# LSTM set-up: the low halves of Wx move from VectorE to TensorE and ScalarE, one high block to GpSimd

### What is the reference?

```python
# x (16, 512, 512), h0 = cond_1024 (16, 512), Wx and Wh (512, 2048), b (2048,), all f32
xW = jnp.einsum('ntd,dg->ntg', x, Wx) + b
def step(carry, xw_t):
    prev_h, prev_c = carry
    a = xw_t + prev_h @ Wh
    i = jax.nn.sigmoid(a[:, :H])
    f = jax.nn.sigmoid(a[:, H:2 * H])
    o = jax.nn.sigmoid(a[:, 2 * H:3 * H])
    g = jnp.tanh(a[:, 3 * H:])
    next_c = f * prev_c + i * g
    next_h = o * jnp.tanh(next_c)
    return (next_h, next_c), next_h
_, hs = jax.lax.scan(step, (h0, zeros), jnp.swapaxes(xW, 0, 1))
return x + jnp.swapaxes(hs, 0, 1)
```

### Which lines change?

TensorE multiplies the f32 blocks 0 to 2 of Wx with a scaled unit matrix and adds the high half times minus the unit matrix, half a block (`k`) at a time, into one of three pairs of PSUM banks. ScalarE copies each half block out as f16 (`take_low`). GpSimd makes the high half of block 3 of Wx and VectorE its low half. Wh's first high block comes right after the scale of Wh on ScalarE. The search of the largest x comes after the scale of Wx, the halving of the bias and the high half of h0 go to ScalarE, the matmuls that opened the accumulators are left out, and the low part of the second quarter of x is made at the end of step 0. The input part of the first pair takes the blocks in the order 0, 1, 3, 2.

```diff
+PE_LOW = 3
...
+        wx_units = [sb(f"wx_unit{k}", [128, 128], F32) for k in range(2)]
...
-        x_acc = [psum(f"x_acc{i}", [128, NG, GL], F32) for i in range(2)]
-        wx_sums = acc[1][:, 1, 0:4]
-        wh_sums = acc[0][:, 1, 0:4]
+        x_accs = psum("x_accs", [128, 2, NG, GL], F32)
+        x_acc = [x_accs[:, i] for i in range(2)]
         mailbox = [psum(f"mailbox{n}", [128, 512], F32) for n in range(NG)]
         preact = [mailbox[n][:, 0:96].rearrange("p (k b) -> p k b", b=B) for n in range(NG)]
         cell = [mailbox[n][:, 128:128 + 2 * B] for n in range(NG)]
+        wx_sums = mailbox[0][:, 256:260]
         x_sums = mailbox[1][:, 256:257]
+        wh_sums = mailbox[0][:, 260:264]
+        rooms = [acc[p][:].rearrange("p b (q g) -> p b q g", g=GL) for p in range(2)]
+        rooms.append(x_accs[:].rearrange("p b n g -> p b n g"))
+        room_of = (0, 1, 2, 0, 1, 0)
+        room_free = (0, 0, 0, 1, 2, 4)
...
+            pool.wait_ge(units_ready, 2)
+            for cols, scale in ((slice(0, 64), scale_bits[:, 0:1].bitcast(F32)), (slice(64, GL), half_scale[:, 0:1])):
+                pool.tensor_scalar(w_high["wx"][:, C - 1, :, cols], w32["wx"][:, C - 1, :, cols], scale, None, ALU.mult)\
+                    .then_inc(wx_last_high, 1)
...
-            act.wait_ge(wx_scale_ready, 1)
-            for c in range(C):
-                high_of_w("wx", 0, c, wx_high_done)
             def high_of_x(chunk, q):
                 two = slice(QUARTER // 2 * q, QUARTER // 2 * (q + 1))
                 act.activation(x_halves[:, two, :, 0, :], x_ring[chunk % 2][:, two, :].rearrange("p t (c b) -> p t c b", b=2 * B),
...
 
             rescale = [act.alloc_register(f"rescale{p}") for p in range(2)]
             b_scale = [act.alloc_register(f"b_scale{p}") for p in range(2)]
+            def place_bias(pair):
+                act.activation(x_acc[pair % 2], b_rows[:], ACT.Copy, scale=b_scale[2 * pair // CHUNK % 2]).then_inc(bias_placed, 1)
+
+            def fill(t):
+                act.activation(acc[t % 2][:, :, 0:GL], x_acc[t // 2 % 2], ACT.Copy, scale=step_mask[:, t % 2:t % 2 + 1])\
+                    .then_inc(acc_filled, 1)
+
+            def take_low(k):
+                c, n = divmod(k, NG)
+                act.wait_ge(low_placed, k + 1)
+                act.activation(w_low["wx"][:, c, n * Q:(n + 1) * Q].rearrange("p (b q) g -> p b q g", q=2), rooms[room_of[k]], ACT.Copy)\
+                    .then_inc(wx_low_done, 1)
+
+            act.wait_ge(wx_scale_ready, 1)
+            high_of_w("wx", 0, 0, wx_high_done)
+            high_of_w("wx", 0, 1, wx_high_done)
+            take_low(0)
+            high_of_w("wx", 0, 2, wx_high_done)
+            take_low(1)
+            take_low(2)
+            take_low(3)
+            act.wait_ge(b_loaded, 16)
+            act.activation(b_rows[:, :, 64:GL], b_rows[:, :, 64:GL], ACT.Copy, scale=0.5).then_inc(b_ready, 1)
             act.wait_ge(wh_scale_ready, 1)
             high_of_w("wh", 1, 0, wh_high_done)
+            take_low(4)
             act.wait_ge(x_loaded[0], 16)
             act.wait_ge(x_scale_ready, 1)
             high_of_x(0, 0)
-            high_of_w("wh", 1, 1, wh_high_done)
-            high_of_x(0, 1)
-            high_of_w("wh", 1, 2, wh_high_done)
-            high_of_w("wh", 1, 3, wh_high_done)
+            act.wait_ge(zeroed, 6)
+            act.activation(h_halves[1][:, :, 1, :], h0_feat[:], ACT.Copy, scale=scales[0][:, 2:3]).then_inc(h_high_ready, NG)
             act.reg_load(rescale[0], inverses[0][0:1, 3:4])
             act.reg_load(b_scale[0], scales[0][0:1, 3:4].bitcast(I32))
-
-            def place_bias(pair):
-                act.activation(x_acc[pair % 2][:], b_rows[:], ACT.Copy, scale=b_scale[2 * pair // CHUNK % 2]).then_inc(bias_placed, 1)
-
-            def fill(t):
-                act.activation(acc[t % 2][:, :, 0:GL], x_acc[t // 2 % 2][:], ACT.Copy, scale=step_mask[:, t % 2:t % 2 + 1])\
-                    .then_inc(acc_filled, 1)
-
             act.wait_ge(b_ready, 1)
-            act.wait_ge(acc_opened, 2 * NG + 2)
+            act.wait_ge(wx_low_done, 3)
             place_bias(0)
             place_bias(1)
+            high_of_w("wh", 1, 1, wh_high_done)
+            take_low(5)
+            high_of_w("wh", 1, 2, wh_high_done)
+            high_of_x(0, 1)
             act.wait_ge(mask_ready, 2 * Q)
             act.wait_ge(x_summed, 1)
+            act.wait_ge(wx_low_done, 2 * PE_LOW)
             fill(0)
+            high_of_w("wh", 1, 3, wh_high_done)
...
+            def place_low(k):
+                c, n = divmod(k, NG)
+                room = rooms[room_of[k]]
+                if room_free[k] > 0:
+                    pe.wait_ge(wx_low_done, room_free[k])
+                for unit, cols in enumerate((slice(0, 64), slice(64, GL))):
+                    for b in range(2):
+                        q = n * Q + 2 * b
+                        pe.matmul(room[:, b, :, cols], wx_units[unit][:], w32["wx"][:, c, q:q + 2, cols], start=unit == 0, stop=False,
+                                  skip_group_check=True)
+                pe.wait_ge(wx_high_done, c + 1)
+                for b in range(2):
+                    q = n * Q + 2 * b
+                    last = pe.matmul(room[:, b], minus_unit[:], w_high["wx"][:, c, q:q + 2], start=False, stop=True, skip_group_check=True)
+                last.then_inc(low_placed, 1)
+
+            pe.wait_ge(minus_ready, 1)
+            pe.wait_ge(units_ready, 2)
+            for k in range(4):
+                place_low(k)
             pe.wait_ge(tops_ready, 2)
             pe.matmul(wh_sums[:, 1:3], ones[:], tops[:, 1:3], start=True, stop=True).then_inc(sums_ready, 1)
+            for k in range(4, 2 * PE_LOW):
+                place_low(k)
 
             def input_part(pair, of):
                 for c in of:
...
                                          start=False, stop=c == C - 1, skip_group_check=True)
                 return last
 
-            pe.wait_ge(wx_low_done, C)
             pe.wait_ge(zeroed, 6)
-            for p in range(2):
-                for n in range(NG):
-                    for j in range(Q):
-                        opened = pe.matmul(acc[p][32 * j:32 * j + 32, n, 0:GL], h_halves[0][:, 0, 0:2], w_high["wx"][:, 0, j],
-                                           start=True, stop=False, skip_group_check=True)
-                    opened.then_inc(acc_opened, 1)
-            for i in range(2):
-                for j in range(Q):
-                    opened = pe.matmul(x_acc[i][32 * j:32 * j + 32], h_halves[0][:, 0, 0:2],
-                                       w_high["wx"][:, 0].rearrange("p (n q) g -> p q n g", q=Q)[:, j],
-                                       start=True, stop=False, skip_group_check=True)
-                opened.then_inc(acc_opened, 1)
             pe.wait_ge(x_ready, 1)
             pe.wait_ge(bias_placed, 1)
-            input_part(0, (0, 1, 2, 3)).then_inc(x_summed, 1)
+            pe.wait_ge(wx_low_done, 4)
+            input_part(0, (0, 1))
+            pe.wait_ge(wx_last_low, 1)
+            input_part(0, (3,))
+            pe.wait_ge(wx_low_done, 2 * PE_LOW)
+            input_part(0, (2,)).then_inc(x_summed, 1)
             pe.wait_ge(bias_placed, 2)
             input_part(1, (0, 1))
             pe.wait_ge(acc_filled, 1)
...
                     if 2 * pair >= T:
                         pe.wait_ge(acc_filled, t + 2)
                     elif t % 2 == 1:
+                        if t == 1:
+                            pe.wait_ge(x_ready, 2)
...
+            dve.wait_ge(diagonal_ready, 1)
+            dve.tensor_scalar(minus_unit[:], diagonal[:], 0.0, -1.0, ALU.is_equal, ALU.mult).then_inc(minus_ready, 1)
             for c in range(C):
                 search_w("wx", 0, c)
             dve.wait_ge(dve_setup, count[0])
             dve.tensor_reduce(tops[:, 0:1], w_tops[:, 0], AX.X, ALU.max).then_inc(tops_ready, 1)
-            dve.wait_ge(x_loaded[0], 16)
-            dve.tensor_reduce(x_top[:], x_ring[0][:], AX.XY, ALU.max, apply_absolute_value=True).then_inc(x_top_ready, 1)
+            dve.wait_ge(h0_loaded, 16)
+            then(dve.tensor_reduce(tops[:, 2:3], h0_feat[:], AX.XY, ALU.max, apply_absolute_value=True))
             dve.wait_ge(sums_ready, 1)
             scale_of(wx_sums, 0, 1)
             dve.tensor_scalar(half_scale[:, 0:1], wx_scale, 0.5, None, ALU.mult).then_inc(wx_scale_ready, 1)
-            dve.wait_ge(h0_loaded, 16)
-            then(dve.tensor_reduce(tops[:, 2:3], h0_feat[:], AX.XY, ALU.max, apply_absolute_value=True))
+            dve.tensor_scalar(wx_units[0][:], diagonal[:], 0.0, wx_scale, ALU.is_equal, ALU.mult).then_inc(units_ready, 1)
             dve.wait_ge(wx_scale_ready, 1)
+            dve.tensor_scalar(wx_units[1][:], diagonal[:], 0.0, half_scale[:, 0:1], ALU.is_equal, ALU.mult).then_inc(units_ready, 1)
+            dve.wait_ge(x_loaded[0], 16)
```

(34 more changed lines are left out.)

### What does the profiler show before the change?

The page is one execution under the profiler, slowest core; times in us unless marked ns, Lnnn a source line. Parts: engine busy times, 40 slices in busy tenths (PEclk is TensorE's granted clock), DMA queues, the critical chain, the costliest instruction groups (busy, mean ns, idle before and its releaser), DMA issues.

```text
span 1854.4 us, 106048 instructions
## 1 busy us (share of the span) xinstructions
PE 1674.3 (90%) x45116; PEld 1065.3 (57%) x45116; DVE 1713.2 (92%) x9739; ACT 1011.4 (55%) x3985; POOL 539.3 (29%) x1560
## 2 busy tenths in 40 slices
PE   1999999999999999999999999999999999999997
PEld 0555555555555555555555555555555555555555
DVE  8999999999999999999999999999999999999998
ACT  4555555555555555555555555555555555555554
POOL 0222223322332222233223332222232233322222
PEclk9999999999999999999999999999999999999999
DMA  5000000000000000000000000000000000000000
GB/s 210 15 26 21 21 23 23 21 21 26 21 21 26 21 21 21 26 21 21 26 21 21 26 21 21 21 27 21 21 26 21 21 24 24 21 21 27 18 12 14
DMA packets 39067, 49.03 MB, mean 26 GB/s; under 512 B 4416, under 2 KB 36160, under 8 KB 38592
## 3 DMA queue, kind: packets, MB, share of 16 engines
q1 hardware_dynamic: 37152, 37.77, 6.3%
q10 hardware_dynamic: 1440, 4.49, 0.6%
HBM read 25.46 MB, written 16.78 MB: 23 GB/s over the span
## 4 chain that ended last, share of the span: by engine, by line
DVE 70%; PE 19%; ACT 7%; issue 3%; DMA 1%; ACTq 0%; DVEq 0%
DVE turned L510 22%; DVE mailbox L514 13%; PE acc L311 12%; DVE products L523 11%; ACT gates L260 7%; PE acc L317 7%; DVE h_halves L538 5%; DVE h_halves L547 3%; DVE gates L532 3%; DVE x_halves L493 3%; DVE out_ring L575 3%; DVE h_feat L542 3%; DVE x_tops L586 2%; DVE mailbox L528 2%; DMA wh<-in_wh 1%
## 5 line engine op out<-in xcount | busy, mean ns | idle before, releaser
L311 PE MATMUL acc<-wh_low,h_halves 128*32 128x256 f16 x16384 | 719.4, 274 | 135.6 <-DVE h_halves L538 133.8
L317 PE MATMUL acc<-wh_high,h_halves 128*32 128x256 f16 x16384 | 722.3, 275 | 0.0
L303 PE MATMUL x_acc<-wx_high,x_halves 128*32 128x512 f16 x8192 | 621.5, 380 | 1.1 <-ACT x_acc L234 1.1
L311 PEld LDWEIGHTS acc<-wh_low,h_halves 128*32 128x32 f16 x16384 | 390.5, 96 | 395.3 <-DVE h_halves L538 383.8
L260 ACT ACTIVATE gates<-mailbox 128x96 f32<-128x96 f32 x1024 | 257.1, 251 | 634.1 <-DVE mailbox L514 634.1
L510 DVE STREAM_TRANSPOSE turned<-acc 128x256 f32<-128x256 f32 x1024 | 458.9, 448 | 57.2 <-PE acc L317 51.4
L194 POOL TENSOR_SCALAR o_gate<-gates,scales 128x32 f32<-128x32 f32 x1024 | 372.7, 364 | 419.4 <-ACT gates L265 419.4
L186 POOL TENSOR_TENSOR o_preact<-turned 128x32 f32<-128x32 f32 x512 | 163.4, 319 | 892.0 <-DVE turned L510 892.0
L317 PEld LDWEIGHTS acc<-wh_high,h_halves 128*32 128x32 f16 x16384 | 343.6, 96 | 113.8
L303 PE MATMUL x_acc<-wx_low,x_halves 128*32 128x512 f16 x4096 | 399.2, 380 | 0.0
L237 ACT ACTIVATE acc<-x_acc,step_mask 128x512 f32<-128x512 f32 x512 | 334.8, 654 | 4.7 <-PE x_acc L303 4.7
(11 more groups left out here) (67 smaller groups left out, 696.5 us busy)
## 6 DMA issues: line engine op xcount, KB each, us to landing
out<-out_ring SPq DMA_DIRECT2D x128, 128.0 KB, 2.1
x_ring<-in_x SPq DMA_DIRECT2D x120, 128.0 KB, 2.9
wx<-in_wx ACTq DMA_DIRECT2D x4, 512.0 KB, 8.1
wx<-in_wx SPq DMA_DIRECT2D x4, 512.0 KB, 8.1
wh<-in_wh SPq DMA_DIRECT2D x4, 512.0 KB, 16.7
wh<-in_wh ACTq DMA_DIRECT2D x4, 512.0 KB, 17.1
x_ring<-in_x SPq DMA_DIRECT2D x2, 512.0 KB, 16.7
b_rows<-in_b ACTq DMA_DIRECT2D x1, 256.0 KB, 21.4
```

The source lines that it names most:

```text
L303: last = pe.matmul(x_acc[pair % 2][32 * j:32 * j + 32], x_halves[:, pair % (CHUNK // 2), c, half], w[:, c].rearrange("p (n q) g -> p q n g ...
L311: pe.matmul(acc[par][32 * j:32 * j + 32, n, 0:GL], h_halves[1 - par][:, c, 0:2], w_low["wh"][:, c, n * Q + j], start=False, stop=False, sk ...
L317: last = pe.matmul(acc[par][32 * j:32 * j + 32, n, 0:GL], h_halves[1 - par][:, c, 1:3], w_high["wh"][:, c, n * Q + j], start=False, stop=c ...
```

### How long did it take before?

| | before |
|---|---|
| median of 3 runs | 1856.46 us (1856.39 to 1856.46) |
| the profiled execution | 1856.47 us, span 1854.4 us |
| VectorE (DVE) busy | 1713.2 us, 92% |
| TensorE (PE) busy | 1674.3 us, 90% |
| ScalarE (ACT) busy | 1011.4 us, 55% |
| GpSimd (POOL) busy | 539.3 us, 29% |
| the chain that ended last | DVE 70%, PE 19%, ACT 7%, issue 3%, DMA 1% |

### What happened to the run time?

Run time stayed within half a per cent, down by 0.15%.

The kernel after the change takes 1853.55 us (median of 20 runs, 1852.71 to 1854.64), before 1856.41 us (median of 20, 1856.24 to 1856.61): ratio 0.9985, 95% interval 0.9979 to 0.9991. That is 2.86 us less, and the spread of the runs has grown from 0.37 us to 1.93 us.

What follows compares the result with a forecast made beforehand. The start of the first transpose was taken to decide the change, with ScalarE as the long chain before it: 1856.5 - 4.3 (earlier transpose) + 0.4 (low part of x) = 1852.6 us, likely between 1850.3 and 1856.6.

Steps and rivals of the forecast that it cites:

- three of Wx's four low blocks leave VectorE: Set-up before the first transpose: VectorE keeps one low block of Wx; each low block took about 2.4 us there.
- ScalarE would be the long chain afterwards: Set-up from 18.0 us: ScalarE's high blocks, copies, small operations and waiting were to end at 43.9 us.
- The wait for TensorE: Set-up on ScalarE: an estimated 2.0 us of waiting for TensorE.
- The copies out of PSUM: Set-up on ScalarE: six half-block copies at an estimated 1.05 us each, 6.3 us in all.
- 46.9 us was forecast: End of set-up: first transpose at 46.9 us, 4.3 us earlier than 51.18 us.
- The 0.4 us given back by the low part of x: Second quarter of x on VectorE: its low part, 0.40 us, moves behind step 0 and gives back 0.4 us.
- GpSimd's high block would be hidden: Set-up on GpSimd: its high block has from 18 to 31 us and should add no time.
- The way to the slower side, TensorE slow for all six half blocks,: Set-up on TensorE: f32 subtraction at about 4 us per half block, kernel near 1860.5 us; slower by over 0.2% had 0.08.
- The other part of that rival: TensorE's queue in set-up: sum for Wh's scale behind four half blocks, that scale some 5 us later than before.
- The chance of 0.48 for faster by over 0.2%: Whole kernel: chance 0.48 for a time below 1852.7 us; within 0.2% had 0.44.

### Why the time was as predicted, and its steps only partly

The forecast was 1852.6 us, between 1850.3 and 1856.6; 1853.55 us were measured, against 1856.41 us before. The main cause of the gain is the one it named: three of Wx's four low blocks leave VectorE, whose chain of eight low blocks had set the start of step 0. With these three put back on VectorE and the rest of the change kept, the kernel took 1856.59 us where the kernel before took 1855.18 us beside it; the change as a whole is worth -2.86 us, so by the medians the move is worth 4.3 us and the remainder costs 1.4 us. Of those 1.4 us, 0.8 us is a slower step 0, and 0.5 us a wait of VectorE for ScalarE's last high block of Wh that arose only in that kernel; up to the first transpose the move is worth 3.3 to 4.2 us.

- **That ScalarE would be the long chain afterwards** held only in part. From 31.2 to 45.4 us the chain is nearly all ScalarE's; from 19.5 to 31.2 us it is TensorE's. With the f32 matmuls left out (the low halves then hold only minus the high half) the kernel was 4.99 us faster than before, so TensorE's f32 work costs 2.1 us, partly as ScalarE's waits and partly through the clock in step 0, which did not fall there. ScalarE's durations alone show none of it.
- **The wait for TensorE was put at 2.0 us; this is the term that was mis-sized most.** It measured 4.11 us in one execution (2.02 + 0.94 + 1.15) and 2.98 us in another (1.50 + 0.33 + 1.15). Up to 1.3 us of the first wait is a late start and not TensorE's pace: the first half block started at 19.4 us, 1.3 us after its unit matrices were ready, since TensorE's queue had the sum for x before it and VectorE was still searching x. No run shows how much of that would come back. The first half block took 4.6 us in the first of them and the third and fourth 2.17 us each. At the quick pace, two f16 matmuls of 512 columns take 0.43 us and the f32 matmuls over the same 1,024 columns 1.74 us, four times as long. The Trainium skill's page FP8 and Floating Point Precision (TensorE Precision Notes) says that true FP32 takes four passes through the array; the trace agrees, with 1.74 against 0.43 us.
- **The copies out of PSUM were put at 1.05 us and take 0.92 us** from start to start (24.06 to 24.98 us): 0.8 us less for six. Together with the waits, the first transpose came at 48.40 us and in the other execution at 47.47 us, where 46.9 us was forecast; from 51.18 us that is 2.8 and 3.7 us earlier, and not 4.3 us.
- **The 0.4 us given back by the low part of x, which moved behind step 0, were wrong in cause.** With that part still behind step 0 and TensorE kept busy up to it with idle matmuls, the first two transposes were 3.52 us apart, as the 3.51 us of before: it costs nothing there. What is given back is the clock. TensorE stood for 2.43 us until the last low block of Wh was ready, the granted clock then fell to 0.50 (1.2 GHz), and the transposes lay 4.40 us apart, 0.89 us more than before, and 4.01 us in the other execution.
- **That GpSimd's high block would be hidden** held: it ended at 24.05 us and was needed at 33.42 us, though its wide operation takes 4.15 us. With it on ScalarE the kernel was 0.90 us slower than with it on GpSimd, though it is 2.1 us of work: in the trace it moved the fourth copy by only 0.27 us, as it fell into ScalarE's waits for TensorE.
- **The way to the slower side, TensorE slow for all six half blocks,** didn't come: its pace doubled during the first or second one. The other part of that rival, the sum for the scale of Wh queued behind four half blocks, did come: VectorE waited 2.62 us for it. It cost nothing there, because the scale was still ready 0.4 us before ScalarE could use it. With 158 idle matmuls before its set-up work and in its waits, TensorE did the first half block in 2.25 us, and the kernel took 4.47 us less than before, 1.6 us more of a gain than the change alone. The granted clock in the profile reads 1.00 over the slow half blocks, so there the pace has to be read from the matmuls: two of the same shape took 0.85 us at 23.17 us and 0.43 us at 26.36 us. The Trainium skill's page TensorE: Matmul & The Clock Gate (Part 1) says that the array is throttled unless activity releases it, and that the moment of release differs between runs of the same kernel. The two profiles of the same kernel bear this out: its first copy started at 24.06 and at 23.53 us.

The chance of 0.48 for faster by over 0.2% stood on a sum just past that mark; the gain came out at 0.15% (0.09% to 0.21%). What stays open is where the 1.9 us of spread between runs come from. The early pace and the clock in step 0 both differ between executions, but with TensorE kept busy from 6 us on the runs still spread over 1.57 us, and with its waits before step 0 filled over 1.74 us; no run removed both.

### What carries over to other kernels?

When work is moved from the engine of the long chain onto TensorE during set-up, cost its first piece at TensorE's slow pace (here 3.9 to 4.6 us in place of 2.2 us), and at four times the f16 time if it is f32; the new chain may run through TensorE even where its total looks small. Then look at what TensorE does just before the main loop: in this kernel the clock fell after a wait of 2.43 us for another engine's last block, and the first step took 0.5 to 0.9 us longer. Idle matmuls gave back 1.0 us where they filled the waits before the loop and 1.6 us where they came before the set-up's own matmuls (medians, each with an interval of about 1.7 us to either side of its ratio, so the traces carry them). Look also at what stands ahead of the new work in its engine's queue: here a sum for x, whose input came 1.1 us after the new work's own.

### What did the hardware show that was not expected?

- The granted clock reads 1.00 while matmuls run at half pace early in the execution, and 0.50 when they do so later: two f16 matmuls of 512 columns took 0.85 us at 23.17 us under a reading of 1.00. In these traces the matmuls' own times tell the pace of that stretch, and the reading does not.
- The same wait before step 0 was not followed by the lower clock each time. In both executions of the kernel after, TensorE waited 2.43 us for the last low block of Wh and the clock fell to 0.50. Without the f32 matmuls it waited 2.44 us for the same block and step 0 ran at 1.00. No run shows what decides it.
- GpSimd makes 1,536 f16 elements per partition from f32 in 4.15 us, ScalarE in 1.56 us. (The profile's spans of GpSimd are rough; its narrow operation, of 512 elements, started 1.55 us before the wide one.)
